# Scaling the rows of layer norm 1 on GpSimd instead of VectorE

**Profiler page.** The page is one execution under the profiler, slowest core; times in us unless marked ns, Lnnn a source line. Parts: engine busy times, 40 slices in busy tenths (PEclk is TensorE's granted clock), DMA queues, the critical chain, the costliest instruction groups (busy, mean ns, idle before and its releaser), DMA issues.

```text
span 970.6 us, 15494 instructions; the slowest of 8 cores (944.6 to 970.6 us)
## 1 busy us (share of the span) xinstructions
PE 853.4 (88%) x5508; PEld 475.8 (49%) x5508; DVE 446.6 (46%) x772; ACT 283.0 (29%) x470; POOL 214.7 (22%) x234
## 2 busy tenths in 40 slices
PE   0567999998999799959998989999989999997985
PEld 0332333344454354436666656666656666562332
DVE  3857533367445852213433333433333433343878
ACT  1557224444414112213332323322223232220000
POOL 0200000000000010033444534435444445341000
PEclk9979999999999999989999999999999999997999
DMA  8899999302155019255769496677896888868997
GB/s 260 209 153 109 109 114 113 46 19 59 39 121 114 1 14 203 93 172 99 208 138 218 121 177 203 108 148 153 187 195 143 148 172 155 172 139 284 320 328 318
DMA packets 41545, 147.54 MB, mean 152 GB/s; under 512 B 16972, under 2 KB 19276, under 8 KB 35968
## 3 DMA queue, kind: packets, MB, share of 16 engines
q0 software_dynamic: 25040, 86.09, 50.1%
q1 hardware_dynamic: 11760, 45.79, 14.8%
q10 hardware_dynamic: 4672, 14.68, 4.5%
HBM read 278.12 MB, written 66.06 MB: 355 GB/s over the span
## 4 chain that ended last, share of the span: by engine, by line
PE 52%; DMA 26%; DVE 9%; issue 7%; ACT 3%; POOL 2%; SPq 0%; DVEq 0%; ACTq 0%; POOLq 0%
DMA fmB<-w,hbuf 16%; PE psA L595 7%; PE psB L595 7%; DMA fmA<-y_dr 5%; PE psG L595 5%; PE psC L607 3%; PE psD L608 3%; PE psF L607 3%; PE psD L595 2%; PE psH L608 2%; PE psE L614 2%; PE psH L595 2%; PE psF L743 2%; DMA xres<-x_in 2%; PE psH L744 2%
## 5 line engine op out<-in xcount | busy, mean ns | idle before, releaser
L462 POOL DMA_INDIRECT y_dr<-warena,hbuf x78 | 77.7, 997 | 195.0 <-DVE warena L1510 99.1
L1509 DVE COPY warena<-psF 128x512 f32<-128x512 f32 (+1 forms) x39 | 26.9, 689 | 77.7 <-PE psH L608 70.8
L1509 DVE COPY warena<-psC 128x512 f32<-128x512 f32 (+1 forms) x39 | 26.9, 689 | 77.1 <-PE psD L608 66.9
L614 PE MATMUL psE<-idbf,stage 128*128 128x128 bf16 x368 | 30.5, 230 | 31.9 <-DVE stage L1183 31.7
L428 POOL DMA_DIRECT2D warena<-sw x2 | 1.1, 537 | 249.5 <-PE psE L614 249.5
L1100 ACT COPY hbuf<-psE 128x1024 bf16<-128x1024 bf16 (+1 forms) x48 | 41.7, 870 | 40.8 <-PE psE L614 40.8
L1100 ACT COPY fmB<-psE 128x1024 bf16<-128x1024 bf16 x30 | 30.4, 1012 | 48.8 <-PE psE L614 48.8
L614 PEld LDWEIGHTS psE<-idbf,stage 128*128 128x128 bf16 x368 | 25.7, 104 | 38.0 <-issue 36.3
L595 PE MATMUL psG<-fmB 128*128 128x256 bf16 x320 | 41.5, 273 | 1.4 <-ACT fmB L1100 1.4
L595 PE MATMUL psB<-fmB 128*128 128x256 bf16 x320 | 41.5, 273 | 0.0
L595 PE MATMUL psA<-fmB 128*128 128x256 bf16 x320 | 41.5, 273 | 0.0
(11 more groups left out here) (411 smaller groups left out, 1971.2 us busy)
## 6 DMA issues: line engine op xcount, KB each, us to landing
warena<-w POOLq DMA_DIRECT2D x8, 2048.0 KB
fmA<-y_dr SPq DMA_DIRECT2D x32, 512.0 KB, 12.6
w_bf<-w POOLq DMA_DIRECT2D x4, 2048.0 KB, 90.0
warena<-w POOLq DMA_DIRECT2D x8, 1024.0 KB
fmA<-w_bf SPq DMA_DIRECT2D x4, 2048.0 KB
fmA<-w POOLq DMA_DIRECT2D x4, 2048.0 KB
out<-xres ACTq DMA_DIRECT2D x16, 512.0 KB, 8.4
warena<-sw POOLq DMA_DIRECT2D x3, 2048.0 KB, 17.6
```

Of the source, the lines that this page charges most:

```text
L462: e.indirect_dma_start(out=y_dr, out_offset=bass.IndirectOffsetOnAxis(ap=sidx[0:n, c:c + 1], axis=0), in_=ybuf[r][0:n, :], in_offset=None, ...
L614: m = e.transpose(o, i, iden[b:b + p, b:b + p])
L1509: e.tensor_copy(ybuf[u % 4][0:n, 0:512], pc[0:n, :]).then_inc(*dve.tick("yev0", b, i))
```

**Starting point.**

| what | value |
|---|---|
| time, median of 3 (lowest to highest) | 975.75 us (967.82 to 1080.23) |
| profiled execution: its time, the span of its slowest core | 972.2 us, 970.6 us |
| busy share of the span: TensorE, VectorE, ScalarE, GpSimd | 88%, 46%, 29%, 22% |
| VectorE per row tile, mean: `bn_stats` L1168 and L1169, `bn_aggr` L1171, scaling L1183 | 682, 674, 209 and 809 ns |
| VectorE busy from 15 to 30, 30 to 45, 45 to 60 us | 12.24, 12.03, 12.17 us of 15 |
| TensorE busy in the same stretches | 3.06, 8.63, 8.47 us of 15 |
| granted TensorE clock in the same stretches | 1.00, 1.00, 0.61 |

**Computes.**

```python
def _layernorm(x, axis=-1, eps=1e-5):
    m = jnp.mean(x, axis=axis, keepdims=True)
    v = jnp.var(x, axis=axis, keepdims=True)
    return (x - m) / jnp.sqrt(v + eps)
...
    x = x + _L0_attn_ref(_layernorm(x, axis=-1), ...)   # shell, charge, phi, causal softmax, V, out
    x = x + _L0_ffn_ref(_layernorm(x, axis=-1), ...)    # gate, top 2 of 16 experts, shared expert
```

**Change tried.** GpSimd scales the 16 tiles of layer norm 1, in a loop of its own, from the same `xres`, mean and root into the same stage buffers. The loads of `wv` and `woT` are issued inside this loop, ahead of tile 8, and the casts of the experts' weights after the loop. TensorE waits for GpSimd's scaling instead of VectorE's, and the double-buffered statistics of VectorE and ScalarE wait until GpSimd has read those of two tiles ago. Layer norm 2 stays on VectorE.

```diff
@@ -401,12 +401,21 @@
         e.affine_select(idbf[:, :], ones1[:, :], [[1, 128]], ALU.is_equal, 0.0,
                         channel_multiplier=-1).then_inc(*pool.tick("idbf"))
         e.dma_start(out=bout_row, in_=W["L0_attn_b_out"][None, :]).then_inc(landed("bo"), 16)
-        for g in range(8):
-            e.wait_ge(landed(f"x{g}"), 16)
-        e.dma_start(out=wv_nat.rearrange("p (a b) -> p a b", b=2048),
-                    in_=W["wv"].rearrange("p (a b) -> p a b", b=2048)).then_inc(landed("wv"), 16)
-        e.dma_start(out=wo_t.rearrange("p (a b) -> p a b", b=2048),
-                    in_=W["woT"].rearrange("p (a b) -> p a b", b=2048)).then_inc(landed("woT"), 16)
+
+        for tt in range(NTT):
+            if tt == 8:
+                for g in range(8):
+                    e.wait_ge(landed(f"x{g}"), 16)
+                e.dma_start(out=wv_nat.rearrange("p (a b) -> p a b", b=2048),
+                            in_=W["wv"].rearrange("p (a b) -> p a b", b=2048)).then_inc(landed("wv"), 16)
+                e.dma_start(out=wo_t.rearrange("p (a b) -> p a b", b=2048),
+                            in_=W["woT"].rearrange("p (a b) -> p a b", b=2048)).then_inc(landed("woT"), 16)
+            e.wait_ge(*act.of("rstd", 1, tt))
+            if tt >= 2:
+                e.wait_ge(*pe.of("lntr", 1, tt - 2))
+            at = tt % 2 * 2
+            e.tensor_scalar(ln_stage(1, tt), xres[:, tt * D:(tt + 1) * D], aggo[:, at:at + 1], lncol[:, at + 1:at + 2],
+                            ALU.subtract, ALU.mult).then_inc(*pool.tick("lnm", tt))
 
         def pieces(ap):
             return ap.rearrange("p (a b) -> p a b", b=2048)
@@ -615,7 +624,7 @@
             return m
 
         def ln_transpose(ln, tt):
-            e.wait_ge(*dve.of("lnm", ln, tt))
+            e.wait_ge(*(pool.of("lnm", tt) if ln == 1 else dve.of("lnm", 2, tt)))
             bank = ln1_bank(tt) if ln == 1 else psE
             transposes([bank[:, dc * 128:(dc + 1) * 128] for dc in range(8)],
                        [ln_stage(ln, tt)[:, dc * 128:(dc + 1) * 128] for dc in range(8)],
@@ -966,6 +975,8 @@
             ag = aggo[:, tt % 2 * 2: tt % 2 * 2 + 2]
             lc = lncol[:, tt % 2 * 2: tt % 2 * 2 + 2]
             e.wait_ge(*dve.of("bag", ln, tt))
+            if ln == 1 and tt >= 2 or ln == 2 and tt < 2:
+                e.wait_ge(*pool.of("lnm", tt - 2 if ln == 1 else NTT - 2 + tt))
             e.activation(lc[:, 0:1], ag[:, 1:2], AF.Ln, bias=1e-5).then_inc(*act.tick("lnv", ln, tt))
             e.wait_ge(*act.last())
             e.activation(lc[:, 1:2], lc[:, 0:1], AF.Exp, scale=-0.5).then_inc(*act.tick("rstd", ln, tt))
@@ -1189,8 +1202,6 @@
                 if s % 2 == 0:
                     e.wait_ge(landed(f"x{s // 2}"), 16)
                 ln_stats(1, s)
-            if 1 <= s < NTT + 1:
-                ln_scale(1, s - 1)
             if s % 4 == 0 and 8 <= s:
                 c = (s - 8) // 4
                 e.wait_ge(*pe.of("n2", c))
```

**Outcome.** The edit cost 2.7% of the run time.

The kernel became slower: 1000.91 us in the median of four executions (992.36 to 1035.7), against 974.18 us (967.82 to 1080.23) for the kernel before. The ratio is 1.0267, with a 95% interval from 1.0153 to 1.0381, so the change costs between 15 and 37 us; whether that is more than 2%, the interval leaves open.

A forecast was written before the change was run, and what follows sets the result against it. Layer norm 1 was taken as bound by a cross-engine round of four tiles; about 1.2 us in each of two or three rounds plus perhaps 2 us before gave 4 to 6; 4 off about 972 gave 968 us, range 959 to 979.

The forecast's parts named there:

- the price of GpSimd's operation: Layer norm 1: GpSimd's scaling of one row tile, estimated at 1.0 to 1.3 us from a memset of 0.951 us.
- The break-even in the prediction: Layer norm 1: GpSimd could begin near 44.3 us, so its time replaces 2.37 us, up to 46.67 us.
- a round: Layer norm 1: four row tiles crossing VectorE, ScalarE and TensorE; about 1.2 us gained in each of two or three.
- The gain that was forecast: Layer norm 1: 4 to 6 us in sum from shorter rounds and an earlier start; 4 us expected.
- The cap named in the prediction: End of layer norm 1: wo load lands near 67.8 us, so the fold comes forward by about 5 us at most.
- The strongest case for the other side: Layer norm 1: GpSimd takes 3.5 us a row, late wo load, fold near 81 us, kernel about 982 us; slower chance 0.02.
- The later stages shift with the fold: After layer norm 1: later stages hang on TensorE and shift with it; no separate size given.

**Why the prediction was wrong.**

The forecast was 968 us, a gain of 4 us, with a range from 959 to 979 us; the measured time is 1000.91 us, a ratio of 1.0267 (1.0153 to 1.0381). The main cause is the length of one operation: GpSimd takes 3.776 us to scale a tile of 128x1024, VectorE took 0.809 us. Sixteen tiles in a row fill GpSimd for 60.3 us, TensorE waits 59.6 us for the scaling where it waited 37.6 us before, and the fold (the matrix product that ends the stage) starts 23.2 us later in the median over the cores (71.63 to 94.81 us). With the operation cut to 256 columns, 1.22 us a tile, and all waits left as they are, the ratio falls to 0.9968 (0.9924 to 1.0012) and the fold starts at 68.56 us.

**The step that failed is the price of GpSimd's operation.** No row of the kernel before had it, and the prediction took 1.0 to 1.3 us from the nearest one, a memset of the same shape at 0.951 us. A memset has no input and no arithmetic. On GpSimd the memset took 0.95 us, a copy with conversion 1.04 us, one arithmetic step 2.77 us, two steps 3.64 us, and two steps with the scalars in columns 3.78 us. The stand-in would have been near for a copy; for two arithmetic steps the estimate was three to four times too low. The Trainium skill, in "GPSIMD Engine Reference", section 3.1, "Elementwise — side-by-side cycle accounting", gives 1.03 cycles per element as GpSimd's port-bound rate for bodies with k up to 2, read here as up to two operations, and section 4.1, "Engine selection", says of operations with one input that they run at roughly line rate. At the 1.2 GHz of section 3.1 that would be an estimate of 0.88 us for 1024 elements. The copy's 1.04 us comes near it; the 3.78 us of this operation does not, and the measurement decides.

**The break-even in the prediction gave the right sign; its size is not shown.** It found that GpSimd's operation replaces 2.37 us of a round and gains only below that. At 3.776 us it loses. No run has a constant length near 2.37 us, and the runs point to a lower figure: with forms of different length, most of the long ones first, that take 2.38 us a tile on average, the fold started at 81.27 us, 9.6 us later than before, and a straight line between 1.22 us a tile (68.56 us) and 3.78 us (94.81 us) meets the old start at about 1.5 us, an estimate. At 3.776 us the operation is in any case no longer one delay in a round of four tiles. Four tiles take 15.1 us by themselves, more than the 12.7 us that a round took before (41.42 to 54.15 us between two sums of squares), and GpSimd becomes the engine that sets the pace of the whole stage. The second of these two sums in the kernel before:

```profile
54.15 0.68 DVE L1197 TENSOR_SCALAR s1c<-psF 64x512 f32<-64x512 f32 x1 [2.32 <-PE psF L595]
```

**The gain that was forecast exists, at the price that was assumed.** With the operation cut to 256 columns, 1.22 us a tile, the fold came forward by 3.1 us in the median and the mean span of the eight cores fell by 4.7 us (2.6 to 6.9), against 4 us forecast. The slowest core's time moved by 0.3%, which its interval does not tell from nothing. The cap named in the prediction, that the fold cannot start before the wo load has landed, showed in the same run: on the slowest core the fold waited 2.91 us for it.

**The strongest case for the other side was the one that came, with too small a sum.** It took 3.5 us a tile, let the late wo load set the start of the fold near 81 us, and named 982 us (its own terms, 972 us and the 7.8 us from 73.22 to 81, give 980). That lies above the range, and slower by over 2% had a chance of 0.02. The load did not set the start: it landed near 81 us and the fold began 14 us later. With its issue put back to about 37 us and nothing else changed, the fold started at 97.68 us in the median, no earlier than with the late issue, and the ratio was 1.0216 (1.0098 to 1.0333). What sets the start is the last tile: GpSimd ended it near 86.4 us, and transposes, projection, squares and norm still follow for 9 us, from 86.4 to 95.4 us, which that sum left out: its own last row, near 78 us, and these 9 us would have given 87.

**The later stages shift with the fold, as was assumed.** The mean span of the eight cores grew by 22.9 us in the profiled execution, for a fold that is 23.2 us later. Seven cores became 15.5 to 23.1 us longer, core 1 48.4 us. Much of that is spread between executions: in another execution of the same changed kernel core 1 took 969.8 us instead of 1001.8. Two neighbouring cores end 11 to 18 us apart, and which of them is later changes; core 1 was the earlier of its pair before and the later after. What makes it so stays open. The slowest core's time scatters with it (992.36 to 1003.45 us in three executions), while the mean span stayed within 0.5 us.

**What did not cause it.** GpSimd doing the same 16 operations into a spare buffer, while VectorE scaled as before, left the total at a ratio of 1.0006 (0.9967 to 1.0045), with the casts of the experts' weights issued near 90 us instead of 38 to 42. The fold started 3.2 us later and the mean span of the cores grew by 2.4 us (0.7 to 4.1). So the work on GpSimd as such and the late casts together account for about 4 us of the 23 at most; the rest is that TensorE waits for the result.

**What to carry to other kernels.**

Price an operation on another engine by a row of the same kind, with arithmetic and with the same number of steps; a memset or a copy of the same shape gave only the floor here. Where no such row exists, work out the length at which the move breaks even, and the length at which the new engine alone sets the pace (tiles times length against the span of the stage), and let the chances follow how far the unknown length is from both. Then follow the sum from the last tile to the end of the stage, not to the first thing that could be late. And where the slowest core's time scatters from one execution to the next, compare the mean span of the cores as well: here it showed a gain of 4.7 us and a cost of 2.4 us that the slowest core's time could not tell from noise.

**What the runs showed of the hardware.**

A `tensor_scalar` of GpSimd from f32 to bf16 on 128 partitions takes 3.3 ns a column with two arithmetic steps, and about 0.4 us beside; the input in bf16 hardly helps (1.93 against 2.07 us for 512 columns, the latter with the scalars in columns). VectorE's scaling and GpSimd's operation disturb each other when they meet. Where GpSimd did the same 16 operations into a spare buffer beside VectorE's scaling, the slowest core shows 1535 ns at most instead of 814 for VectorE (another core 2305), and 4938 instead of 3790 for GpSimd, while VectorE's `bn_stats` stayed at 696 ns at most. The Trainium skill, in "SBUF — State Buffer", section "Who interferes with whom", states that `tensor_scalar` can take a pair of ports that VectorE shares with GpSimd, and that whoever issues first then has the pair for the whole instruction while the other blocks. The trace agrees with it that each can hold the other up, and not that the first keeps the pair throughout: VectorE's scaling of 1.53 us began at 56.46 us, after a GpSimd operation that ran from 56.27 to 60.05 us, and ended at 57.99 us, in its midst.
